# Token rows scattered per round into fixed expert regions; six shared tiles at each end

### What does this kernel compute?

```python
h_shared = gelu(xf @ shared_w1 + shared_b1) @ shared_w2 + shared_b2
routing = softmax(xf @ router_w + router_b)          # 1536 tokens, 8 experts
sel_w, sel_idx = top_k(routing, 2)
sel_w = sel_w / (sum(sel_w, axis=-1) + 1e-09)
combine = zeros((T, 8)).at[arange(T)[:, None], sel_idx].add(sel_w)
for e in range(8):
    y = gelu(xf @ exp_w1[e] + exp_b1[e]) @ exp_w2[e] + exp_b2[e]
    residual = residual + combine[:, e:e + 1] * y
out = h_shared + residual                            # 256 -> 1024 -> 256
```

### What was edited?

The table of rows gets a fixed region of 12 tiles for each expert, so that a row's place needs only its rank within its expert so far, and no count over all tokens. Ranks are made round by round (`rank`, `slots`), and each round's six scatters are issued on their own: those of round 0 between two units of the last attention round, those of rounds 1 and 2 behind attention, and six after the last router. The table grows from 31 to 96 tiles and is zeroed in 24 pieces by the sync engine during attention. In the last attention round the output product, residual and normalisation of the round before come a unit earlier, and its router and choice come before the last unit ends. A tile of sorted rows is loaded from a row index computed on the device (`tables`), and the gathers use slots computed later (`homes`). There are 6 shared tiles before the sorted ones and 6 after, with the final additions grouped anew.

```diff
-FIRST = 7
+FIRST = 6
...
+REGION = TILES
+ZEROINGS = 24
...
-        rows = dram("rows", [SLOT_TILES * P, D])
+        rows = dram("rows", [EXPERTS * REGION * P, D])
...
-        GROUPS = ([0], [1, 2], [3, 4, 5, 6], [7, 8, 9, 10], [11])
+        GROUPS = ([0], [1, 2], [3, 4], [5, 6, 7], [8, 9], [10, 11])
...
+            def zero_rows(k):
+
+                sp.wait_ge(S["pr_tr"], k + 1)
+                n = EXPERTS * REGION // ZEROINGS
+                sp.dma_start(rows[n * P * k:n * P * (k + 1)].rearrange("(p c) d -> p c d", c=n),
+                             zero[:].unsqueeze(1).broadcast_to([P, n, D])).then_inc(S["zeroed"], 16)
...
 
-            store_round(0)
+            sp.wait_ge(S["zero_set"], 1)
+            for k in range(ZEROINGS):
+                zero_rows(k)
+                if k == 2 * ZEROINGS // 3:
+                    store_round(0)
...
+            sp.wait_ge(S["tables_ready"], 1)
             sp.wait_ge(S["scattered"], 16 * TOP * TILES)
             for n in range(4):
-                load(FIRST + n, rows_t, n)
+                load(FIRST + n, rows_t, sorted_row(n))
             with sp.Fori(4, SLOT_TILES) as n:
-                load(FIRST + n, rows_t, n)
+                load(FIRST + n, rows_t, sorted_row(n))
...
+            def scatter(i, first, end_):
+
+                pool.wait_ge(S["zeroed"], 16 * ZEROINGS)
+                pool.wait_ge(S["slots_ready"], i + 1)
+                pool.wait_ge(S["xf_kept"], R_TILES * (i + 1))
+                for n in range(first, end_):
+                    j, c = R_TILES * i + n // TOP, n % TOP
+                    g.indirect_dma_start(rows, bass.IndirectOffsetOnAxis(slot_i[:, c, j:j + 1], 0),
+                                         xf[:, j, :], None).then_inc(S["scattered"], 16)
+
...
             head_bias(0)
-            for i in range(ROUNDS):
+            for i in range(ROUNDS - 1):
...
+            last = ROUNDS - 1
+            dst, piece = split_piece(0, last)
+            multiply(UNITS * last)
+            high_part(dst, piece)
+            multiply(UNITS * last + 1)
+            scatter(0, 0, EACH // 2)
+            tail_root(last - 1)
+            scatter(0, EACH // 2, EACH)
+            multiply(UNITS * last + 2)
+            low_part(dst, piece, last)
+            for n in range(R_TILES):
+                keep(last - 1, n)
+            multiply(UNITS * last + 3)
             pool.wait_ge(S["w_lo"], PIECES)
             for layer in range(2):
                 tell_weights(0, layer)
-            tail_root(ROUNDS - 1)
-            for n in range(R_TILES):
-                keep(ROUNDS - 1, n)
             for layer in range(2):
                 load_raw(1, layer)
-
-            pool.wait_ge(S["zeroed"], 16)
-            pool.wait_ge(S["slots_ready"], 1)
-            pool.wait_ge(S["xf_kept"], TILES)
-            for j in range(TILES):
-                for c in range(TOP):
-                    g.indirect_dma_start(rows, bass.IndirectOffsetOnAxis(slot_i[:, c, j:j + 1], 0),
-                                         xf[:, j, :], None).then_inc(S["scattered"], 16)
+            scatter(1, 0, EACH)
+            tail_root(last)
+            scatter(2, 0, EACH)
+            for n in range(R_TILES):
+                keep(last, n)
+            scatter(last, 0, EACH)
...
                     g.indirect_dma_start(yr[:, n % YR_BUFS, c, :], None, ys,
-                                         bass.IndirectOffsetOnAxis(slot_i[:, c, j:j + 1], 0))\
+                                         bass.IndirectOffsetOnAxis(home_i[:, c, j:j + 1], 0))\
...
-            act.wait_ge(S["zero_set"], 1)
-            act.wait_ge(S["txt_loaded"], 16 * ROUNDS)
-            act.dma_start(rows.rearrange("(t p) d -> p t d", p=P)[:],
-                          xf_s[:, 0, :].unsqueeze(1).broadcast_to([P, SLOT_TILES, D])).then_inc(S["zeroed"], 16)
...
+                    if not after and u == 3:
+                        router_exp(i - 1)
...
-                    if before and u == 3:
+                    if before and u == (3 if after else 2):
...
+                ch.settled()
+                step(e.tensor_copy(g_idf[:], g_idx[:, :, 0:TOP]))
+                mine = slice(R_TILES * i, R_TILES * (i + 1))
+                for c in range(TOP):
+                    ch.ends(e.tensor_tensor(pick[:, c, mine, :],
+                                            numbers[:, 43:43 + EXPERTS].unsqueeze(1).broadcast_to(R8),
+                                            g_idf[:, :, c:c + 1].broadcast_to(R8), ALU.is_equal))
+                ch.settled()
+                e.tensor_tensor(cnt[:, mine], pick[:, 0, mine], pick[:, 1, mine], ALU.add).then_inc(S["cnt_ready"], 1)
+
...
+                step(e.tensor_tensor(gate[:, R_TILES * i:R_TILES * (i + 1), :], g_max[:, :, 0:TOP],
+                                     g_rec[:].unsqueeze(2).broadcast_to([P, R_TILES, TOP]), ALU.mult))
+
+            def slots(i, bank):
+
+                dve.wait_ge(S["rank_mm"], i + 1)
+                e.tensor_tensor(where[:], ps[:, bank, RANK_AT:RANK_AT + R_TILES * EXPERTS]
+                                .rearrange("p (n e) -> p n e", e=EXPERTS),
+                                base[:].unsqueeze(1).broadcast_to(R8), ALU.add).then_inc(S["rank_read"], 1)
+                dve.wait_ge(S["rank_read"], i + 1)
+                mine = slice(R_TILES * i, R_TILES * (i + 1))
+                step(e.tensor_tensor(wsel[:].rearrange("p c n e -> p c (n e)"),
+                                     where[:].rearrange("p n e -> p (n e)").unsqueeze(1)
+                                     .broadcast_to([P, TOP, R_TILES * EXPERTS]),
+                                     pick[:, :, mine, :].rearrange("p c n e -> p c (n e)"), ALU.mult))
+                step(e.reduce_sum(slot_f[:, :, mine], wsel[:], AX.X))
+                e.tensor_copy(slot_i[:, :, mine], slot_f[:, :, mine]).then_inc(S["slots_ready"], 1)
...
-                    if before and u == 2:
+                    if after and before and u == 2:
                         residual(i - 1, 1)
                     select(n - 1)
-                    if before and u == 3:
+                    if before and u == (3 if after else 2):
                         tail_normalise(i - 1)
                     if n + 1 < UNITS * ROUNDS:
                         shift(n + 1)
@@ -895,25 +958,29 @@
                         spread(i + 1, "ve_ready")
                     if i > 1 and u == 0:
                         router_logits(i - 2)
+                    if not after and u == 0:
+                        slots(i - 3, SIDE_BANK["R"][0])
+                        residual(i - 1, 0)
+                        residual(i - 1, 1)
+                    if not after and u == 1:
+                        residual(i - 1, 2)
+                        tail_spread(i - 1)
                     if i > 1 and u == 1:
                         choose(i - 2)
-                    if before and u == 1:
+                        gates(i - 2)
+                    if after and before and u == 1:
                         residual(i - 1, 0)
-                    if before and u == 2:
+                    if after and before and u == 2:
                         residual(i - 1, 2)
                         tail_spread(i - 1)
+            router_logits(ROUNDS - 2)
...
+            slots(ROUNDS - 3, SIDE_BANK["R"][0])
+            choose(ROUNDS - 2)
             select(UNITS * ROUNDS - 1)
-            router_logits(ROUNDS - 2)
-            choose(ROUNDS - 2)
...
+            def homes():
+
+                step(e.tensor_tensor(moved[:], end[:], n_til[:], ALU.subtract))
+                step(e.scalar_tensor_tensor(moved[:], moved[:], float(P), base[:], ALU.mult, ALU.subtract))
                 for c in range(TOP):
-                    ch.ends(e.tensor_tensor(wsel[:], where[:], pick[:, c], ALU.mult))
-                    ch.settled()
-                    ch.ends(e.reduce_sum(slot_f[:, c], wsel[:], AX.X))
-                    ch.settled()
-                e.tensor_copy(slot_i[:], slot_f[:]).then_inc(S["slots_ready"], 1)
+                    step(e.tensor_tensor(msel[:], moved[:].unsqueeze(1).broadcast_to([P, TILES, EXPERTS]), pick[:, c],
+                                         ALU.mult))
+                    step(e.reduce_sum(home_f[:, c], msel[:], AX.X))
+                step(e.tensor_tensor(home_f[:], home_f[:], slot_f[:], ALU.add))
+                e.tensor_copy(home_i[:], home_f[:]).then_inc(S["homes_ready"], 1)
...
+                step(e.tensor_tensor(t_til[:], t_cmp[:],
+                                     n_til[0:1, 0:EXPERTS - 1].unsqueeze(1).broadcast_to([1, SLOT_TILES, EXPERTS - 1]),
+                                     ALU.mult))
+                step(e.reduce_sum(local_f[:], t_til[:], AX.X))
+                step(e.tensor_tensor(local_f[:], numbers[0:1, 12:12 + SLOT_TILES], local_f[:], ALU.subtract))
+
+                step(e.tensor_scalar(local_f[:], local_f[:], float(REGION - 1), None, ALU.min))
```

(181 more changed lines are left out.)

### What does the profiler show before the change?

One profiled execution on the slowest core, in us unless ns is written; L12 is line 12 of the kernel. 1 busy time (PEld: TensorE's weight loads), 2 busy tenths in 40 slices (PEclk: granted clock), 3 DMA queues, 4 the chain that ended last, 5 costly groups with the idle time before them and its releaser, 6 DMA issues.

```text
span 502.8 us, 13580 instructions
## 1 busy us (share of the span) xinstructions
PE 431.4 (86%) x4490; PEld 368.6 (73%) x4491; DVE 285.4 (57%) x771; ACT 158.7 (32%) x346; POOL 260.3 (52%) x279
## 2 busy tenths in 40 slices
PE   3787577877887687997999999999999999999980
PEld 2555446565575465996899899998989999999970
DVE  5457747757748567753655544455554544555582
ACT  0124142413422213331233333333333333333320
POOL 2215424413502433779989989968874650001772
PEclk9799798979978698997999999999999999999995
DMA  8766100000100016333546536545463211111443
GB/s 264 255 211 240 37 3 3 10 26 3 35 11 4 32 58 205 117 116 106 166 133 237 176 136 232 185 136 167 145 241 126 83 42 41 42 42 40 127 130 121
DMA packets 33157, 56.36 MB, mean 112 GB/s; under 512 B 4384, under 2 KB 24352, under 8 KB 33120
## 3 DMA queue, kind: packets, MB, share of 16 engines
q0 software_dynamic: 9664, 33.82, 20.3%
q1 hardware_dynamic: 17536, 17.37, 10.8%
q10 hardware_dynamic: 5920, 4.65, 2.9%
HBM read 41.41 MB, written 14.42 MB: 111 GB/s over the span
## 4 chain that ended last, share of the span: by engine, by line
PE 50%; POOL 5%; issue 4%; DVE 2%; DMA 2%; ACT 0%; DVEq 0%
PE ps L1334 41%; PE ps L1363 6%; POOL rows L474 5%; PE ps L1325 2%; DMA raw<-ys,slot_i 1%; DVE h L1022 1%; DMA rows<-xf,slot_i 0%; DVE h_lo L993 0%; DMA xs<-rows 0%; PE ps L1202 0%; PE ps L1181 0%; POOL raw L500 0%; DVE bn L743 0%; PE ps L1193 0%; POOL rstd L391 0%
## 5 line engine op out<-in xcount | busy, mean ns | idle before, releaser
L1334 PE MATMUL ps<-ring,h_hi 128*128 (+1 forms) x672 | 131.5, 289 | 0.5 <-DVE h_lo L993 0.5
L1334 PE MATMUL ps<-ring,x_hi 128*128 (+1 forms) x344 | 120.4, 411 | 2.7 <-issue 2.7
L1334 PEld LDWEIGHTS ps<-ring,h_hi 128*128 128x128 f32 x672 | 107.8, 192 | 0.9 <-issue 0.9
L370 POOL TENSOR_TENSOR ring<-raw,ring 128x1024 fp32r<-128x1024 f32 x40 | 95.5, 2388 | 3.0
L1334 PE MATMUL ps<-ring,h_lo 128*128 (+1 forms) x336 | 95.4, 284 | 0.0
L630 ACT CAST h_hi<-ps 128x512 fp32r<-128x512 f32 x84 | 45.2, 590 | 120.5 <-PE ps L1363 120.4
L1334 PEld LDWEIGHTS ps<-ring,x_hi 128*128 128x128 f32 x344 | 65.7, 191 | 16.7 <-issue 3.0
L985 DVE TENSOR_TENSOR hp<-ps,b1s 128x512 f32<-128x512 f32 x86 | 58.6, 690 | 30.4 <-ACT hg L639 20.4
L1334 PE MATMUL ps<-ring,x_lo 128*128 (+1 forms) x172 | 68.4, 398 | 0.0
L1334 PEld LDWEIGHTS ps<-ring,h_lo 128*128 128x128 f32 x336 | 64.5, 192 | 0.0
L993 DVE TENSOR_TENSOR h_lo<-ps,h_hi 128x512 fp32r<-128x512 f32 x84 | 54.0, 684 | 16.0 <-ACT h_hi L630 15.9
(11 more groups left out here) (134 smaller groups left out, 554.2 us busy)
## 6 DMA issues: line engine op xcount, KB each, us to landing
raw<-in_exp_w POOLq DMA_DIRECT2D x16, 1024.0 KB, 6.1
raw<-in_shared_w POOLq DMA_DIRECT2D x4, 1024.0 KB, 5.9
b1s<-in_exp_b POOLq DMA_DIRECT2D x8, 512.0 KB, 6.7
rows<-xf_s ACTq DMA_DIRECT2D x1, 3968.0 KB, 13.2
xs<-rows SPq DMA_DIRECT2D x31, 128.0 KB, 2.1
ys<-y SPq DMA_DIRECT2D x31, 128.0 KB, 1.7
px<-in_patches SPq DMA_DIRECT2D x4, 384.0 KB, 6.3
own<-xf SPq DMA_DIRECT2D x4, 384.0 KB, 3.3
```

Source lines behind the costliest of these rows:

```text
L370: g.tensor_tensor(dst(SPLIT), piece, dst(0).bitcast(F32), ALU.subtract).then_inc(S["w_lo"], 1)
L1334: ins = t_.matmul(dst, x_part[:, k, :], w_part, start=(k, c) == (0, 0), stop=(k, c) == (chunks - 1, 2))
```

### What were the times without the change?

| | before |
|---|---|
| time, median of 3 runs | 505.23 us (503.83 to 509.4) |
| time of the profiled execution | 505.65 us |
| its span | 502.8 us |
| PE busy | 431.4 us (86%) |
| DVE busy | 285.4 us (57%) |
| POOL (GpSimd) busy | 260.3 us (52%) |
| ACT busy | 158.7 us (32%) |
| granted PE clock, mean | 0.935 |

### What happened to the run time?

Slower: a run takes 2.8% more time than it did.

The changed kernel takes 521.25 us (median of 4 runs, 519.57 to 524.17); the kernel before took 507.31 us. The ratio is 1.0285, with a 95% interval of 1.0197 to 1.0374. (Times here are medians, ratios are those of the means of the runs.) The profiled execution has a span of 519.1 us against 502.8.

A forecast was written before the change was run, and what follows sets the result against it. TensorE was taken to bound the kernel from the first expert tile to the end of its work. 505.2 - 7.4 (tail) - 7 (seam) + 4 (last attention round) = 494.8 us, said as 495; range 489 to 502 us.

The forecast's parts named there:

- The seam between attention and the tiles: Between attention and the expert tiles: PE idles 10.5 us in three stretches, of which 7 us were taken as won.
- The last attention round: In the last attention round: six scatters on POOL, 6 us, while VectorE waits for earlier residuals; 4 us charged.
- The tail: Behind the last matmul: gathers start a tile earlier, buffers come free sooner, last addition near 491.4 us, 7.4 us less.
- the terms that I named: Tail: last hidden part at 483.42 us, two second layers of 2.82, four additions of 0.48, end near 491.4.
- The way to slower: Round longer by six scatters' 6 us and as much VectorE waiting, seam gives nothing, last gather still late: 517 us.

### Why was the prediction wrong?

I had forecast 495 us, between 489 and 502; the kernel took 521.25 us, against 507.31 before.

**The main cause** is a collision of VectorE with GpSimd. It costs 18 us. The change ends the scatters (the indirect DMAs that sort the rows by expert) sooner, and so GpSimd begins to split the first expert's weights into high and low parts at 210.85 us instead of 227.07. That is just before VectorE makes the tables (which row and which expert each tile has), in line between two tiles; they run from 213.3 to 224.1 us, 8 us later than before, since attention ends later. The new block for the gathers' slots meets a later split. VectorE's steps of 0.2 us then last up to 2.3 us, PE stands for 8.92 and 4.01 us, and at about half its clock it needs 5.5 us instead of 2.8 for the 12 matmuls that follow each stall. With GpSimd made to wait for the two blocks, and nothing else altered, the steps were back at 0.18 us and the kernel took 503.62 us, 0.9922 of the kernel before where the change is 1.0285; with the wait for the tables alone it took 512.04. The kernel before did not have this: its tables ran from 205.4 to 207.0 us, while GpSimd issued scatters, and the issues did not hold VectorE (the tables' steps took 0.37 us and less). Its lines of VectorE and GpSimd (POOL):

```profile
206.53 0.17 DVE L959 TENSOR_SCALAR need<-order_f 1x43 int32<-1x43 f32 x1
...
206.47 0.96 POOL L474 DMA_INDIRECT rows<-xf,slot_i  x1 [0.30 <-issue]
...
227.07 1.05 POOL L365 TENSOR_SCALAR ring<-raw 128x1024 fp32r<-128x1024 f32 x1
```

The same step, `need`, took 2.33 us in the changed kernel. With the waits in and the first six scatters moved behind attention as well, GpSimd again issued scatters until the tables were done, and no wait was needed for them.

The Trainium skill states this sharing on its page "GPSIMD Engine Reference", section 1, "Specifications": GpSimd's interfaces to SBUF are shared with VectorE and contend with its instructions in a two-port performance mode or with two SBUF inputs. The traces agree: a subtraction of 31 numbers with two SBUF inputs took 1.86 us against 0.18, while a reduction of 217 numbers took 0.37 in both kernels, and the bias addition that reads PSUM 0.69 in both.

**The seam between attention and the tiles.** This is the step that failed: I counted 7 of PE's 10.5 idle us at the seam as won and put what GpSimd does next at nothing. The argument behind the 7 us, that six scatters behind the last router end sooner than 24, was right: the last one was issued by 210.8 us in the changed kernel and by 227.0 before (16 us sooner, where I had said 18), and PE no longer waits 3.6 us for the first sorted rows. The size was right too: with GpSimd's two waits in, the stretch from the last attention sum to the last hidden part took 310.9 us, 6.8 less than before. But I asked only what would wait for the scatters, and not what GpSimd would do in the time set free. The collision that followed costs 18.0 us in that stretch, so that it took 11.3 us longer than before, not 7 less.

**The last attention round.** I charged 4 us; the round grew by 7.7, from 25.2 to 32.9 us. I had named both of its causes, the scatters that GpSimd issues in it and the residuals (the additions of attention's output) for which VectorE waits earlier, but weighed them wrongly. With the scatters taken out of the round, and GpSimd's two waits in, it was still 31.5 us; with the residuals, the normalisation, router and choice also in their old places it was 25.2, and the kernel took 497.47 us. How those 6.3 us divide among the steps put back is not shown. VectorE stood 5.8 us in front of a residual that PE could give only after the unit's attention, with the next unit's sums queued behind, and the early normalisation met GpSimd's elementwise work (4.57 us for three steps that took 1.21 in the old place).

**The tail.** I forecast 7.4 us less, and 5.4 came. The direction was right, the reason partly wrong: I took the last gather to wait for a buffer. (The row that I read as the last gather is one issued at 489.97 us, with two more behind it, and the terms that I named add up to 491.0 us, not 491.4.) In both kernels the 24 gathers go out in an unbroken train, one every 1.25 us from the last stored row on (462.88 to 493.4 us before, 478.03 to 508.6 after), and the chain of waits has 6.4 and 6.5 us at its end in which rows still land. A sixth shared tile lets the train start some 6.5 us earlier against the last hidden part (27.0 us ahead of it instead of 20.5), but its last rows still land behind PE's last matmul.

**The way to slower** that I named, 517 us, came near the time by luck: it had the round lengthened by 12 us and nothing lost at the seam.

**What stays open** lies ahead of the last round, where I had put no cost. From the first attention sum to the first sum of the last round the changed kernel takes 98.0 us, against 94.0 before; the four kernels of the experiments, with the same code there, take 97.8 to 98.8. Only 2.6 of these 4.0 us show in the span, since attention began 1.4 us earlier in this execution. In that stretch the table of rows, three times as large, is zeroed in pieces: the DMA engines are busy for 0.48 of the time instead of 0.09, and PE's granted clock is 0.86 instead of 0.91. Whether the zeroing causes the loss is not shown; no run takes it out.

### What carries over to other kernels?

When a change ends a stretch of work early on GpSimd, look up what GpSimd does next, and which VectorE steps with all their data in SBUF stand in line at that time: beside elementwise work they can take as long as GpSimd's operation, not as long as they need (the reductions here did not). Issuing indirect DMAs lengthened them by 0.23 us at most. Two waits on the side that has slack were worth 18 us, more than the change lost. Work that is moved earlier in an in-order queue must be ready at its new place, or all behind it waits too.

### What did the runs show of the hardware that was not expected?

- A VectorE step of 31 or 43 numbers on one partition can last 1.86 or 2.33 us, ending within 0.05 us of the GpSimd operation beside it.
- GpSimd is held in turn: its multiplication of 1.05 us took 2.60 us when VectorE's 1.76 us addition in SBUF ran beside it, in the kernel with both waits. Issuing an indirect DMA, 0.96 us, took 2.48 beside the same addition in the kernel with round 0's scatters behind attention.
- A stall of 4.01 us cost PE 2.7 us more behind it: the granted clock was 0.50 over the next 5.75 us, which is the lower of its two levels, 1.2 GHz. After the stall of 1.29 us the clock stayed at 1.00, and the 12 matmuls took 3.04 us, hardly more than 2.79.
